# Attention A: row sums of the exponentials by a VectorE reduction instead of ScalarE accumulators

## The chip, the cores and the metric

The kernel runs on one core of a Trainium2 chip. The core has five engines with instruction queues of their own: TensorE (matrix products, PE in the profile, with PEld for its weight loads), VectorE (DVE), ScalarE (ACT), GpSimd (POOL) and SyncE (SP, which here issues DMAs). They meet only at semaphores. The metric is the time of one execution on the device in microseconds (us), taken as the median of several runs.

## What is computed

The reference is one layer in four parts, each behind a layer norm and added to the residual x (2 x 1024 tokens of 512): attention A, a mixture of experts, attention B, the same mixture of experts again. The change lies in attention A, in the softmax:

```python
x = conv(inputs, conv_w) + conv_b; q, k, v = split(x)             # W = 128 each, blocks of 128 tokens
qh, kh, vh = (einsum('btd,dhe->bthe', a, w) + b for q, k, v)      # 16 heads of 64
scores = einsum('bqhe,bkhe->bhqk', qh * scale, kh), causal mask
p = softmax(scores, axis=-1)
o = einsum('bhqk,bkhe->bqhe', p, vh); o = einsum('bqhe,hed->bqd', o, wo) + bo
return o.reshape(N, L, W) @ proj_w + proj_b
```

## The kernel before

The 2048 tokens are four groups of 512, and a group is four blocks of 128. A step handles four heads (HPS) of one block, so a group has 16 steps (STEPS) and the stage 64. `attention_a_stage` writes one program for each engine; in each, `group(i, last)` runs over the slots u = 0 to STEPS + DRAIN. The first three groups run in a loop, the last is written out. A slot does different parts of several steps at once: TensorE makes the scores of steps u and u+1 in every even slot (L585, `score_pair`), the product vo of values and output weights of step u (L605, through the helper lines L65 to L67), the transposes of the probabilities of step u-3 (L620) and the product of probabilities and vo of step u-4 (L631). Every fourth step ends a block, and the output projection (L643) follows two slots later. In slots 16 to 19 (`proj_at`) TensorE also projects the queries and keys of the next group, four products a slot.

The other engines of a step:

- VectorE adds the mask to the scores (L469, out of PSUM into `prob`), takes the row maxima of four heads (L471), then waits for the four exponentials of the step before (L474), makes the reciprocals of that step's row sums (L478) and last the shift of its own step (L481). What comes next in a slot is work for other steps: the low halves of the next group's inputs (`split`, L452, helper L82) in slots 14 and 17, the key copies (`k_out`, L459) in slots 16 to 19, the output's addition to x (L506), and in the last group one statistics operation a slot for the next layer norm (`entry.stat`, L493, helper L746).
- ScalarE copies vo of step u out of PSUM (L395; it waits for that product and for the value product of step u-4), the turned probabilities of step u-3 (`probT`, L403), and then makes the four exponentials of step u in place (L412), one for each head, because each head has a bias column of its own in `shift`. Each also writes its row sum into `sums`, which in the profile is an instruction of its own, ACTIVATION_READ_ACCUMULATOR. Query copies (`q_out`, L386) and the high halves of the next inputs (L374, helper L77) come in between.
- GpSimd waits for the reciprocals of a step and multiplies `prob` by them (L548). Between steps it adds pieces of other weights (`head_sum`, L530 and L536), and before each group it adds the projection bias to the group's whole x (L542, 128x2048).

The order of the work is that of these programs: each engine's queue is in order, and the waits (`wait_ge`) are placed by hand. `prob` has four buffers, `sums`, `rsum`, `shift` and `probT` two each. No DMA takes part in a step.

Of the kernel before, what the change touches and what calls it, by code (L numbers as in the profile page):

```python
# [10 lines left out]
ACT = mybir.ActivationFunctionType  # L11
ALU = mybir.AluOpType
AX_X = mybir.AxisListType.X
# [17 lines left out]
STEPS = GT * BLOCK_STEPS  # L31
SCALE_A = EA ** -0.5
# [42 lines left out]
def take_hi(act, hi, src):  # L75

    return act.activation(hi, src, ACT.Copy)  # L77
# [226 lines left out]
def attention_a_stage(nc, psum, sem, x_sb, ident, qkvT, pre, entry, dram):  # L304
    with ExitStack() as ctx:
        def buf(name, shape, dt=F32):
# [13 lines left out]
        shift = buf("shift", [P, 2, HPS])  # L320
        prob = buf("prob", [P, 4, HPS, P])
        sums = buf("sums", [P, 2, HPS])
# [2 lines left out]
        oT = buf("oT", [P, 2, P])  # L325

        names = ("w_hi w_lo vo_made vo_hi vo_lo bias_made bias_ready hi lo vhi vlo projected qh kh scored "
                 "masked max_ready shift exp_done rsum_ready normed vo_done vo_ready probs_turned probT_ready "
                 "pv_done oT_ready y_done y_added pb_added")
        s = {n: sem("a_" + n) for n in names.split()}  # L330

# [37 lines left out]
        @block.scalar  # L369
        def _(act):  # L370
            act.wait_ge(pre["in"], pre["total"])
            def split(i, o):
                src = qkvT[:, o, ds(i * GROUP, GROUP)]
                take_hi(act, s_hi[:, o, :], src).then_inc(s["vhi"] if o == 2 else s["hi"], 1)  # L374

            for w in range(2):
                take_hi(act, wqk_hi[:, w, :], pre["wqk"][:, w, :]).then_inc(s["w_hi"], 1)
            split(0, 0)
            split(0, 1)
            act.wait_ge(s["bias_made"], 1)  # L380
            act.activation(obias[:, :], psum[:, 0, 0:1], ACT.Identity, bias=pre["bo"][:, 0:1]).then_inc(s["bias_ready"], 1)

            def q_out(i, n):
                t = n // 2
                act.wait_ge(s["projected"], N_PROJ * i + n + 1)
                act.activation(qh[:, t, :], proj_ps(n), ACT.Identity, bias=pre["bq"][:, t:t + 1]).then_inc(s["qh"], 1)  # L386

            def group(i, last):
                for u in range(STEPS + DRAIN):
                    if u < STEPS:  # L390

                        act.wait_ge(s["vo_done"], STEPS * i + u + 1)
                        if u >= 4:
                            act.wait_ge(s["pv_done"], STEPS * i + u - 3)
                        act.activation(vo[:, u % 4, :], vo_ps[u % 2], ACT.Copy).then_inc(s["vo_ready"], 1)  # L395
                    if u in proj_at and not last:
                        q_out(i + 1, proj_at[u][0])
                    if TURN <= u < STEPS + TURN:
                        t = u - TURN
                        act.wait_ge(s["probs_turned"], STEPS * i + t + 1)  # L400
                        if t >= 2:
                            act.wait_ge(s["pv_done"], STEPS * i + t - 1)
                        act.activation(probT[:, t % 2, :], turn_ps[t % 2], ACT.Copy).then_inc(s["probT_ready"], 1)  # L403
                    if u < STEPS:

                        act.wait_ge(s["shift"], STEPS * i + u + 1)
                        if u >= 2:

                            act.wait_ge(s["rsum_ready"], STEPS * i + u - 1)
                        for m in range(HPS):  # L410
                            p = prob[:, u % 4, m, :]
                            act.activation(p, p, ACT.Exp, bias=shift[:, u % 2, m:m + 1], scale=SCALE_A,  # L412
                                           accum_out=sums[:, u % 2, m:m + 1]).then_inc(s["exp_done"], 1)
                    if u == STEPS - 3 and not last:
                        split(i + 1, 0)
                        split(i + 1, 1)
                    if u == STEPS + 1 and not last:
                        act.wait_ge(s["vo_done"], STEPS * i + STEPS)
                        split(i + 1, 2)
                    if u >= PV and is_block_end(u - PV):  # L420
                        b = (u - PV) // BLOCK_STEPS
                        act.wait_ge(s["pv_done"], STEPS * i + u - PV + 1)
                        if b >= 2:
                            act.wait_ge(s["y_done"], GT * i + b - 1)
                        act.activation(oT[:, b % 2, :], out_ps[b % 2][:, 0:P], ACT.Identity,
                                       bias=obias[:, 0:1]).then_inc(s["oT_ready"], 1)
                    if u in proj_at and not last:
                        q_out(i + 1, proj_at[u][2])
                    if u == STEPS and last:
                        entry.root(act, 0, 0, AHEAD_GROUPS[0])  # L430

            for n in range(0, N_PROJ, 2):
                q_out(0, n)
                if n < 2 * BLOCK_STEPS:
                    c = n // 2
                    act.wait_ge(s["vo_made"], c + 1)
                    take_hi(act, vo_hi[:, c, :], psum[:, GT + c, :]).then_inc(s["vo_hi"], 1)
            split(0, 2)
            with act.Fori(0, GROUPS - 1) as i:
                group(i, False)  # L440
            group(GROUPS - 1, True)

        @block.vector
        def _(dve):
# [16 lines left out]
            def group(i, last):  # L461
                for u in range(STEPS + DRAIN + 1):
                    if u < STEPS:
                        scores = score_ps[u % 2].rearrange("p (h k) -> p h k", h=HPS)
                        if u >= 4:

                            dve.wait_ge(s["probs_turned"], STEPS * i + u - 3)
                        dve.wait_ge(s["scored"], STEPS * i + u + 1)
                        dve.tensor_tensor(prob[:, u % 4, :, :], scores, mask, ALU.add).then_inc(s["masked"], 1)  # L469
                        dve.wait_ge(s["masked"], STEPS * i + u + 1)  # L470
                        dve.tensor_reduce(mx[:, u % 2, :], prob[:, u % 4, :, :], AX_X, ALU.max).then_inc(s["max_ready"], 1)  # L471
                    if 1 <= u < STEPS + 1:
                        t = u - 1
                        dve.wait_ge(s["exp_done"], HPS * (STEPS * i + t + 1))  # L474
                        if t >= 2:

                            dve.wait_ge(s["normed"], STEPS * i + t - 1)
                        dve.reciprocal(rsum[:, t % 2, :], sums[:, t % 2, :]).then_inc(s["rsum_ready"], 1)  # L478
                    if u < STEPS:
                        dve.wait_ge(s["max_ready"], STEPS * i + u + 1)  # L480
                        dve.tensor_scalar(shift[:, u % 2, :], mx[:, u % 2, :], -SCALE_A, None, ALU.mult).then_inc(s["shift"], 1)  # L481
                    if u == STEPS - 2 and not last:
                        split(i + 1, 0)
                        split(i + 1, 1)
                    if u == STEPS + 1 and not last:
                        split(i + 1, 2)
                    if u in proj_at and not last:
                        k_out(i + 1, proj_at[u][1])
                        k_out(i + 1, proj_at[u][3])
                    if last:  # L490

                        if u < GT * AHEAD_GROUPS[0]:
                            entry.stat(dve, u)  # L493
                        elif u == GT * AHEAD_GROUPS[0]:
                            entry.moments(dve, 0, AHEAD_GROUPS[0])
                        elif u == STEPS + 2:
                            entry.reciprocal(dve, 0, 0, AHEAD_GROUPS[0])
                        elif STEPS + 3 <= u < STEPS + 3 + GT:
                            entry.norm(dve, u - STEPS - 3)
                    if u > Y and is_block_end(u - Y - 1):  # L500
                        b = (u - Y - 1) // BLOCK_STEPS
                        dve.wait_ge(s["y_done"], GT * i + b + 1)
                        if b == 0:
                            dve.wait_ge(s["pb_added"], i + 1)
                        xt = x_sb[:, ds(GT * i + b, 1), :]
                        dve.tensor_tensor(xt, xt, out_ps[b % 2].unsqueeze(1), ALU.add).then_inc(s["y_added"], 1)  # L506

                dve.wait_ge(s["y_added"], GT * i + GT)
# [1426 lines left out]
```

## Time and profile before

| | |
|---|---|
| median of 3 runs | 1326.3 us (1324.85 to 1327.13) |
| the profiled execution, its time | 1325.74 us |
| its span | 1323.9 us |
| busy: PE, PEld | 1157.7 us (87%), 940.7 us (71%) |
| busy: DVE, ACT, POOL | 763.6 us (58%), 470.7 us (36%), 385.4 us (29%) |

The span is the time between the first and the last instruction of the profiled execution. The shares are means over all stages. Attention A is one of them; it follows the convolution and ends before the first mixture of experts. A matmul counts as busy while it is in the pipe, so a busy PE is not one at its peak.

### The profile page before, as it was taken

The page shows a single profiled execution, that of the slowest core. Times are in us where ns is not written, and L with a number is a line of the kernel's source. Part 1 is how long each engine was busy: PE and PEld are TensorE (multiplying, and loading weights), DVE is VectorE, ACT ScalarE, POOL GpSimd, SP SyncE. Part 2 cuts the span into 40 slices and gives each one's busy share as a digit, 9 for nine tenths or more (in the row PEclk, how much of TensorE's full clock was granted, in tenths as well). Part 3 has the DMA queues.
Part 4 walks back from the last instruction along what each step waited for, and adds up shares of the span by engine and source line. Part 5 has one row for each costly group of instructions (what it writes and reads, how often), then busy time and mean ns, then how long its engine had stood idle before and what let it go on. Part 6 is the DMA issues. An engine that isn't in the chain of part 4 may idle for free. (4 is left out here: it accounts for less than half of the span.)

```text
span 1323.9 us, 19636 instructions
## 1 busy us (share of the span) xinstructions
PE 1157.7 (87%) x6442; PEld 940.7 (71%) x6442; DVE 763.6 (58%) x1407; ACT 470.7 (36%) x1212; POOL 385.4 (29%) x338
## 2 busy tenths in 40 slices
PE   6998999999978799869899999999999998379920
PEld 5887787777755589548788888888888885279910
DVE  6301656565767344468586566666566677645444
ACT  3201787877763444134321212111121102154400
POOL 3001253544420544144021213222132100155246
PEclk9999999999998799879999999999999999679975
DMA  7000020111127676453121112112111003467467
GB/s 290 0 0 32 1 81 10 70 40 40 41 80 291 200 238 200 166 165 99 40 73 47 49 32 64 48 38 57 32 63 32 24 1 123 179 211 241 174 210 250
DMA packets 57370, 133.53 MB, mean 101 GB/s; under 512 B 9799, under 2 KB 10055, under 8 KB 56144
## 3 DMA queue, kind: packets, MB, share of 16 engines
q1 hardware_dynamic: 44656, 98.98, 22.1%
q0 software_dynamic: 12640, 33.58, 8.8%
q8 instruction: 45, 0.74, 0.2%
q14 instruction: 29, 0.24, 0.1%
HBM read 101.06 MB, written 39.32 MB: 106 GB/s over the span
## 5 line engine op out<-in xcount | busy, mean ns | idle before, releaser
L1721 DVE SCALAR_TENSOR_TENSOR x_sb<-psum,h_small,x_sb 128x512 f32<-128x512 f32 x256 | 191.6, 749 | 15.3
L935 POOL DMA_INDIRECT f_xg<-xn,f_idx x94 | 99.5, 1059 | 168.6 <-DVE f_idx L1096 90.0
L1271 PE MATMUL psum<-f_gu,f_xT 128*128 x752 | 108.4, 291 | 0.5
L548 POOL TENSOR_TENSOR a_prob<-a_prob,a_rsum 128x512 f32<-128x512 f32 x64 | 66.7, 1042 | 140.5 <-DVE a_rsum L478 140.1
L65 PE MATMUL psum<-h_q_hi,b_xT_hi 128*128 128x512 f32 x256 | 101.5, 396 | 1.6 <-DVE h_q_lo L82 1.6
L1271 PEld LDWEIGHTS psum<-f_gu,f_xT 128*128 128x128 f32 x752 | 98.7, 205 | 4.7 <-issue 3.0
L67 PE MATMUL psum<-h_q_hi,b_xT_lo 128*128 128x512 f32 x256 | 100.0, 391 | 0.0
L66 PE MATMUL psum<-h_q_lo,b_xT_hi 128*128 128x512 f32 x256 | 99.8, 390 | 0.0
L412 ACT ACTIVATE a_prob<-a_prob,a_shift 128x128 f32<-128x128 f32 x256 | 99.3, 397 | 0.7
L992 ACT ACTIVATE f_xT<-psum 128x512 f32<-128x512 f32 x94 | 55.9, 595 | 85.8 <-PE psum L1256 85.8
L1708 DVE TENSOR_TENSOR spare<-psum,spare 128x512 f32<-128x512 f32 x64 | 44.3, 692 | 69.5 <-PE psum L67 69.5
L1658 ACT ACTIVATE h_small<-h_small 128x4 f32<-128x4 f32 x64 | 13.1, 204 | 198.8 <-DVE h_small L1710 198.8
L1256 PE MATMUL psum<-ident,f_xg 128*128 128x128 f32 x376 | 62.9, 295 | 19.8 <-ACT f_xT L992 11.3
L631 PE MATMUL psum<-a_probT,a_vo 128*128 128x128 f32 x512 | 70.2, 280 | 4.4 <-ACT a_probT L403 2.3
L1256 PEld LDWEIGHTS psum<-ident,f_xg 128*128 128x128 f32 x376 | 50.1, 152 | 33.4 <-issue 12.8
L631 PEld LDWEIGHTS psum<-a_probT,a_vo 128*128 128x128 f32 x512 | 62.3, 191 | 10.9 <-ACT a_probT L403 10.6
L1150 DVE COPY f_yo<-psum 128x512 f32<-128x512 f32 x94 | 62.1, 684 | 12.4 <-PE psum L1297 11.7
L82 POOL TENSOR_TENSOR h_kv_lo<-f_raw,h_kv_hi 128x512 fp32r<-128x512 f32 x14 | 17.8, 1293 | 151.4 <-ACT h_kv_hi L77 151.4
L65 PE MATMUL psum<-c_xnT_hi,c_w_hi 128*128 128x512 f32 x144 | 58.5, 406 | 2.2 <-DVE c_xnT_lo L82 2.2
L67 PE MATMUL psum<-c_xnT_hi,c_w_lo 128*128 128x512 f32 x144 | 57.8, 401 | 0.0
L66 PE MATMUL psum<-c_xnT_lo,c_w_hi 128*128 128x512 f32 x144 | 57.5, 399 | 0.0
L82 DVE TENSOR_TENSOR f_hT_lo<-psum,f_hT_hi 128x512 fp32r<-128x512 f32 (+1 forms) x24 | 16.3, 681 | 70.2 <-ACT f_hT_hi L77 70.2
(231 smaller groups left out, 2855.3 us busy)
## 6 DMA issues: line engine op xcount, KB each, us to landing
y<-f_yo SPq DMA_DIRECT2D x94, 256.0 KB, 2.3
f_raw<-in_wB SPq DMA_DIRECT2D x80, 256.0 KB, 2.7
f_raw<-in_wpT SPq DMA_DIRECT2D x8, 1024.0 KB, 5.2
f_yo<-in_down SPq DMA_DIRECT2D x16, 512.0 KB, 4.9
f_gu<-in_gate_up SPq DMA_DIRECT2D x8, 896.0 KB, 9.5
xn<-f_xg SPq DMA_DIRECT2D x24, 256.0 KB, 3.2
out<-x_sb SPq DMA_DIRECT2D x8, 512.0 KB, 4.1
x_sb<-in_x SPq DMA_DIRECT2D x3, 1024.0 KB, 12.5
```

Of the source, the lines that this page charges most:

```text
L65: pe.matmul(out, w_hi, x_hi, start=first, stop=False)
L66: pe.matmul(out, w_hi, x_lo, start=False, stop=False)
L67: return pe.matmul(out, w_lo, x_hi, start=False, stop=last)
L412: act.activation(p, p, ACT.Exp, bias=shift[:, u % 2, m:m + 1], scale=SCALE_A, accum_out=sums[:, u % 2, m:m + 1]).then_inc(s["exp_done"], 1)
L548: pool.tensor_tensor(p, p, rsum[:, u % 2, :].unsqueeze(2).broadcast_to([P, HPS, P]), ALU.mult).then_inc(s["normed"], 1)
L631: ins = pe.matmul(out_ps[b % 2][:, 0:P], vo[:, t % 4, m * W:(m + 1) * W], probT[:, t % 2, m * P:(m + 1) * P], start=c == 0 and m == 0, sto ...
L935: pool.indirect_dma_start(out=xg[:, j % RING, :], out_offset=None, in_=xn_d, in_offset=bass.IndirectOffsetOnAxis(ap=idx[:, j:j + 1].bitcas ...
L992: act.activation(xTs[:, j % XT, :], xt_ps[j % 2], ACT.Copy).then_inc(s["xTs"], 1)
L1150: dve.tensor_copy(yo[:, j % STORES, :], y_ps[j % 3]).then_inc(s["yo"], 1)
L1256: ins = pe.transpose(xt_ps[j % 2][:, k * P:(k + 1) * P], xg[:, j % RING, k * P:(k + 1) * P], ident[:, :])
L1271: ins = pe.matmul(gu_ps[q % 2][:, j % QUAD, :], xTs[:, j % XT, k * P:(k + 1) * P], gu[:, ds(expert[j], 1), k * PAIR:(k + 1) * PAIR].squeez ...
L1721: dve.scalar_tensor_tensor(xt, psum[:, 4 + r, :], prob[:, t % 2, r:r + 1], xt, ALU.mult, ALU.add).then_inc(s["o_added"], 1)
```

## The change

The exponentials lose their accumulator output. VectorE makes the four row sums of a step with one reduction, after its wait for the step's exponentials and before its reciprocal, and waits for the reduction on a new semaphore, `summed`. Nothing else moves: the reciprocals still start by the semaphore's count, GpSimd and TensorE have the same waits, no DMA is added or taken away.

```diff
         names = ("w_hi w_lo vo_made vo_hi vo_lo bias_made bias_ready hi lo vhi vlo projected qh kh scored "
-                 "masked max_ready shift exp_done rsum_ready normed vo_done vo_ready probs_turned probT_ready "
+                 "masked max_ready shift exp_done summed rsum_ready normed vo_done vo_ready probs_turned probT_ready "
...
                             p = prob[:, u % 4, m, :]
-                            act.activation(p, p, ACT.Exp, bias=shift[:, u % 2, m:m + 1], scale=SCALE_A,
-                                           accum_out=sums[:, u % 2, m:m + 1]).then_inc(s["exp_done"], 1)
+                            act.activation(p, p, ACT.Exp, bias=shift[:, u % 2, m:m + 1], scale=SCALE_A).then_inc(s["exp_done"], 1)
...
                         dve.wait_ge(s["exp_done"], HPS * (STEPS * i + t + 1))
+                        dve.tensor_reduce(sums[:, t % 2, :], prob[:, t % 4, :, :], AX_X, ALU.add).then_inc(s["summed"], 1)
+                        dve.wait_ge(s["summed"], STEPS * i + t + 1)
                         if t >= 2:
 
                             dve.wait_ge(s["normed"], STEPS * i + t - 1)
```

## Rows read from the trace of the kernel before

**Rows 1.** Windows, group 0: start:end, us, busy per engine, PEclk, DMA, GB/s.

```profile
core 0: us, PE busy (x) PEld busy (x) DVE busy (x) ACT busy (x) POOL busy (x), PEclk, DMA share, GB/s
148.00:190.00 42.00, 39.75 (x320) 32.35 (x318) 25.64 (x61) 36.72 (x144) 21.97 (x20) 1.00 0.20 64
```

**Rows 2.** Waits of the stage, 148 to 386 us: total us, times, longest.

```profile
DVE a_rsum L478 <- ACT a_prob L412: 44.8, 49, 2.3
...
PEld psum L631 <- ACT a_probT L403: 10.6, 26, 1.1
...
PE psum L631 <- ACT a_probT L403: 2.3, 5, 0.9
```

**Rows 3.** Timeline, middle of group 1: start us, us, engine, line, operation [idle before].

```profile
226.30 0.18 DVE L478 RECIPROCAL a_rsum<-a_sums 128x4 f32<-128x4 f32 x1 [0.33 <-ACT a_prob L412]
...
226.85 0.60 ACT L395 ACTIVATE a_vo<-psum 128x512 f32<-128x512 f32 x1 [0.58 <-PE psum L631]
...
227.35 0.59 ACT L403 ACTIVATE a_probT<-psum 128x512 f32<-128x512 f32 x1
...
227.99 1.16 PE L631 MATMUL psum<-a_probT,a_vo 128*128 128x128 f32 x8
...
229.49 0.18 DVE L478 RECIPROCAL a_rsum<-a_sums 128x4 f32<-128x4 f32 x1 [1.65 <-ACT a_prob L412]
...
231.41 1.06 PE L631 MATMUL psum<-a_probT,a_vo 128*128 128x128 f32 x8
...
232.57 0.60 ACT L395 ACTIVATE a_vo<-psum 128x512 f32<-128x512 f32 x1 [0.35 <-PE psum L631]
```

**Rows 4.** Timeline, fill of group 1.

```profile
212.15 0.69 DVE L471 TENSOR_REDUCE a_mx<-a_prob 128x4 f32<-128x512 f32 x1
...
212.87 0.17 DVE L481 TENSOR_SCALAR a_shift<-a_mx 128x4 f32<-128x4 f32 x1
...
214.76 0.18 DVE L478 RECIPROCAL a_rsum<-a_sums 128x4 f32<-128x4 f32 x1 [0.38 <-ACT a_prob L412]
...
216.92 0.68 DVE L469 TENSOR_TENSOR a_prob<-psum,p_mask 128x512 f32<-128x512 f32 x1
...
217.66 1.16 PE L585 MATMUL psum<-a_kh,a_qh 64*128 64x128 f32 x16 [0.75 <-DVE a_prob L469]
```

**Rows 5.** Timeline, transition from group 0 to group 1.

```profile
187.65 0.69 DVE L471 TENSOR_REDUCE a_mx<-a_prob 128x4 f32<-128x512 f32 x1
...
188.26 0.17 DVE L478 RECIPROCAL a_rsum<-a_sums 128x4 f32<-128x4 f32 x1
...
194.54 0.18 DVE L478 RECIPROCAL a_rsum<-a_sums 128x4 f32<-128x4 f32 x1 [1.72 <-ACT a_prob L412]
...
195.79 4.61 POOL L542 TENSOR_TENSOR x_sb<-x_sb,p_proj_b 128x2048 f32<-128x2048 f32 x1
...
198.79 2.17 DVE L82 TENSOR_TENSOR a_split_lo<-qkvT,a_split_hi 128x512 fp32r<-128x512 f32 x1 [2.34 <-ACT a_split_hi L77]
...
201.67 0.50 PE L65 MATMUL psum<-a_split_hi,a_wqk_hi 128*128 128x512 f32 x1 [0.32 <-DVE a_kh L459]
```

**Rows 6.** Timeline, fill of the last group.

```profile
339.93 0.67 DVE L469 TENSOR_TENSOR a_prob<-psum,p_mask 128x512 f32<-128x512 f32 x1
...
342.04 0.67 DVE L469 TENSOR_TENSOR a_prob<-psum,p_mask 128x512 f32<-128x512 f32 x1
```

**Rows 7.** Operations on the tile prob: count, ns minimum/median/maximum, first and last start.

```profile
L412 ACT ACTIVATE a_prob<-a_prob,a_shift x256: 384/398/417, 150.6 to 381.1; 128x128 f32<-128x128 f32 x128
L412 ACT ACTIVATION_READ_ACCUMULATOR a_prob<-a_prob,a_shift x256: 185/196/218, 150.9 to 381.4; 128x1 f32 x128
...
L471 DVE TENSOR_REDUCE a_mx<-a_prob x64: 685/686/687, 149.7 to 377.1; 128x4 f32<-128x512 f32 x64
```

**Rows 8.** Timeline, two exponentials of the first step.

```profile
150.59 0.40 ACT L412 ACTIVATE a_prob<-a_prob,a_shift 128x128 f32<-128x128 f32 x1
...
150.90 0.19 ACT L412 ACTIVATION_READ_ACCUMULATOR a_prob<-a_prob,a_shift 128x1 f32 x1
150.99 0.39 ACT L412 ACTIVATE a_prob<-a_prob,a_shift 128x128 f32<-128x128 f32 x1
```

## The prediction

> **What bounds the kernel now.** I read the windows first. The change touches one stage, attention A, whose steps begin at about 148 us. In its first group of sixteen steps TensorE is busy 39.75 of 42 us at the full granted clock, ScalarE 36.72, VectorE 25.64 [rows 1]. So TensorE is the engine to explain, ScalarE is close behind, and VectorE looks half free.
>
> The list of waits says who holds whom. VectorE stands 44.8 us in front of the reciprocal, waiting for the exponentials; TensorE stands 10.6 + 2.3 us in front of the value product, waiting for ScalarE's copy of the turned probabilities (probT) [rows 2]. It would be easy to stop there: ScalarE holds both others, the change shortens ScalarE. So the timeline of two steps in the middle of a group comes next [rows 3]. ScalarE copies vo at 226.85, probT at 227.35; TensorE's product (L631), which waited for it, starts at 227.99, then come the next scores, vo product and transposes, and the next even product at 231.41. When that ends, ScalarE copies the next vo at 232.57. From vo to vo is 5.72 us, and the ring is closed: product, vo, probT, product. The vo copy at 226.85 stood idle 0.58 us for TensorE, so ScalarE was through its exponentials before. **The exponentials are not in this ring.** Neither is VectorE, which idled 1.65 us before one reciprocal of that pair. In the middle of a group the change can shorten nothing and has room for what it adds.
>
> At three kinds of places the ring does not rule. In the **fill** (steps 0 to 3 of each of four groups) TensorE waits for VectorE: the scores of steps 4 and 5 (217.66) stand 0.75 us for the mask of step 3 (216.92), which sits in VectorE's queue behind the reciprocal of step 1, and that one behind the exponentials [rows 4]. In the **transition** between groups (three times) VectorE runs without a gap from the maximum of step 14 to the shift of step 15, and the chain ends at TensorE standing 0.32 us at 201.67 for a key copy of VectorE [rows 5]. In the **last group** VectorE also makes one statistics operation a step and runs without gaps in the fill, 2.11 us a step (339.93 to 342.04) [rows 6].
>
> **The change part by part.** Removed: 256 accumulator reads of 0.196 us on ScalarE [rows 7]. They cover each other in part: an exponential starts at 150.59, its read at 150.90, the next exponential at 150.99 [rows 8]. If the next one starts where the read started, a step's four end 0.36 us earlier: four reads cost 3 x 0.09 plus the tail of the last. ScalarE gains 64 x 0.36 = 23 us, nearly all in the ring's shadow. Bounds: no gain, if the next exponential starts no earlier than now, and 4 x 0.196 = 0.78 a step. I take 0.36, because the read's start shows that the pipe can take an instruction there.
>
> Added: 64 reductions of 128x512 on VectorE. The twin of the new operation is the maximum of the same tile, 0.685 to 0.687 us in all 64 [rows 7]; its spread of 2 ns also says that GpSimd's work beside it does not slow this kind of operation. With the new wait on its own result, the reduction holds the reciprocal back by more than that: from a maximum to the shift that waits for it is 212.15 to 212.87, 0.72 us [rows 4], while to an operation that does not wait for it, it is 187.65 to 188.26, 0.61 us [rows 5]. I take 0.72, since reduction, wait and reciprocal repeat maximum, wait and shift. Behind the waiting reciprocal stand the shift of the next step (ScalarE's exponentials wait for it), the next mask (TensorE's scores wait for its slots) and, on GpSimd, the normalisation. The Trainium skill, "VectorE: DVE Perf Modes", section "The DRAIN you can't avoid", holds that between chained VectorE operations a semaphore costs nothing extra. By that a sum would cost 0.61, and the total below would be 17 x 0.11 = 1.9 us lower; the two distances above speak against it.
>
> *Middle of a group: 0.* Cover: 1.65 + 0.33 us of idle VectorE time per pair in groups 0 to 2 [rows 3] against 1.44 us of new work, with the exponentials 0.36 earlier besides. If that cover were gone, every step would pay 0.72 - 0.36.
>
> *Fill of groups 0 to 2.* Two sums (steps 0 and 1) come ahead of the mask that the scores of step 4 wait for, each behind its exponentials: 2 x (0.72 - 0.36) = 0.72; the 0.38 us that VectorE idled at 214.76 [rows 4] becomes the start of the sum. Rounded up I take 0.75. Bounds: 0 if the exponentials give back as much as the sum costs (4 x 0.196 each), 1.44 if they give back nothing.
>
> *Transition, three times.* VectorE has no gap here, so sums 13, 14 and 15 count in full; only the last waits for exponentials, and returns their 0.36. The reciprocal of step 15 (194.54) comes 3 x 0.72 - 0.36 = 1.80 us later. Behind it GpSimd normalises and starts its big addition (195.79, 4.61 us). VectorE's subtraction of two SBUF tensors at 198.79 takes 2.17 us, where a mask addition of the same size takes 0.68 [rows 4]; it ends at 200.96, 0.56 us after GpSimd's addition does (195.79 + 4.61 = 200.40) [rows 5], so it hangs on that; it moves by the same 1.80, and with it the key copy behind it and TensorE's 201.67. The earlier key copies behind the reciprocal of step 15 move too, and with them TensorE's projections; that shift lies ahead of 201.67 on the same path and adds nothing to the 1.80. Bounds: 0 if all is slack, 3 x 0.72 = 2.16 if the exponentials give nothing back.
>
> *Last group.* Two sums in the gapless fill: 2 x 0.72 = 1.44. After that a step asks 2.11 + 0.72 = 2.83 us of VectorE, against the ring's 5.72 / 2 = 2.86: just covered. At the drain ScalarE runs without a break through the last two steps' exponentials to the last copies, and gives back between 0 and 2 x 0.36; I take 0.4. Net 1.0.
>
> **Sum:** 3 x (0.75 + 1.80) + 1.0 = 8.65, say 8.7 us. Counted otherwise: 17 of 64 sums on the path (3 x 5 + 2), 12.2 us, less ten savings of 0.36. The profiled execution took 1325.7 us for a span of 1323.9, 0.6 under the median of 1326.3. On its own time the sum makes 1334.4, on the median **1335.0**.
>
> **Rivals.** (a) *Everything hides.* For it: 44.8 us of idle time before the reciprocals [rows 2] against 64 x 0.69 = 44 us of new work. Against it: the idle time lies in the middles of the groups, the path in fill and transition. It would give 1326.3.
> (b) *Faster.* TensorE's 12.9 us in front of the value product end on ScalarE [rows 2]. Were the vo and probT copies there held by the exponentials in front of them, 0.36 a step would undo these waits, which are about 0.3 to 0.4 each; less the 8.7 of the other places that is 1326.3 - 12.9 + 8.7 = 1322.1. It decides at one row: the vo copy of the even steps must be released by ScalarE's own queue, but it is released by TensorE after 0.58 us of idling [rows 3].
> (c) *Fill only.* The addition of GpSimd and the key copies have slack that I do not see: 3 x 0.75 + 1.0 = 3.3, 1329.6.
> (d) *The exponentials do not come closer* without their reads: 17 x 0.72 = 12.2, 1338.5.
> (e) *Every step pays*, because exponentials, sum and shift become the ring of the stage: 64 x 0.36 = 23, 1349.3. Against it: the idle 1.65 us [rows 3].
>
> **How the numbers follow.** My forecast gets 0.66, (a) 0.12, (b) 0.06, (c) 0.08, (d) 0.05, (e) 0.03. A difference of 0.2% (2.7 us) is about what a measurement of this kernel can tell from no change. Slower by more: forecast, (c), (d) and (e), 0.82; within: (a), 0.12; faster by more: (b), 0.06. The range runs from 1329.0, just under (c), to 1339.5, which takes in (d) and one microsecond if VectorE, at 2.83 of 2.86 us a step, falls behind in the last group. It holds the forecast, (c) and (d), 0.79.
>
> **What would show it.** Right: no reads, exponentials 0.30 us apart; 64 reductions of about 0.69 us with the reciprocal 0.72 after each start; pairs in the middle of a group still 5.7 us apart; the scores of steps 4 and 5 standing some 1.5 us instead of 0.75; GpSimd's big additions, one in each transition, 2.5 us further apart than now; the key copy and TensorE's wait behind the subtraction later by 1.8; the stage's end later by about 8.7, and everything behind it unchanged. Wrong: middle pairs that are shorter (b) or longer (e) than 5.7; additions whose distance grew by only 0.75 (c) or not at all (a); exponentials still 0.39 apart (d); a gain or loss in the stages behind attention A, which I have at zero.

## The result and the profile after

The changed kernel takes 1332.2 us, the median of five runs (1331.45 to 1333.86), against 1326.3 us before (1324.23 to 1327.69): 1.0048 times as long, 95% interval 1.0034 to 1.0063. It is slower by 5.9 us. The profiled execution took 1331.45 us for a span of 1329.7, that is 5.8 us more than the span before. In a later comparison the same kernel gave 1.0049 (e9 below). All ratios in this text are those on record and not quotients of the two medians, from which they differ by up to 0.0008 (here the quotient is 1.0044).

Over the whole span VectorE is busy 806.2 us instead of 763.6, ScalarE 451.8 instead of 470.7, TensorE 1158.1 instead of 1157.7. By these three lines nothing should happen: neither of the two engines that changed is near its limit. So the windows of the stage come first, the same view as [rows 1]: start:end, us, busy time per engine (count), granted clock.

```profile
core 0: us, PE busy (x) PEld busy (x) DVE busy (x) ACT busy (x) POOL busy (x), PEclk, DMA share, GB/s
148.00:190.00 42.00, 39.59 (x316) 32.01 (x317) 33.51 (x75) 32.18 (x87) 21.25 (x20) 1.00 0.18 58
148.00:388.00 240.00, 222.53 (x1608) 177.24 (x1609) 188.62 (x389) 170.73 (x430) 110.12 (x90) 1.00 0.13 40
```

In group 0 VectorE went from 25.64 us to 33.51 and ScalarE from 36.72 to 32.18, and TensorE stayed where it was. The load has moved, and the granted clock is 1.00 through the stage, so the clock has no part in this. The list of waits of the stage (us in total, times, longest) shows the other side of [rows 2]:

```profile
ACT a_vo L395 <- PE psum L632: 27.1, 41, 1.9
DVE a_sums L474 <- ACT a_prob L412: 16.7, 20, 1.4
...
ACT a_prob L412 <- DVE a_shift L482: 10.8, 15, 1.4
PEld psum L632 <- ACT a_probT L403: 9.7, 26, 1.0
PE psum L586 <- DVE a_prob L468: 9.2, 8, 2.2
```

VectorE's 44.8 us in front of the exponentials shrank to 16.7, now in front of the new sums, while TensorE's time in front of the value product moved little: 9.7 us in front of its weight loads and 1.1 us in front of the product itself, 10.8 together, against 10.6 + 2.3 = 12.9 before. Of ScalarE's gain hardly anything reached it. The exponentials now wait for VectorE's shift, and scores wait up to 2.2 us for its masks.

The operations on the tile prob (ns minimum/median/maximum) answer to [rows 7]: the reads are gone, and the new reduction at L474 costs what its twin costs.

```profile
L412 ACT ACTIVATE a_prob<-a_prob,a_shift x256: 384/396/407, 150.7 to 388.2; 128x128 f32<-128x128 f32 x128
L470 DVE TENSOR_REDUCE a_mx<-a_prob x64: 685/686/687, 149.8 to 385.2; 128x4 f32<-128x512 f32 x64
L474 DVE TENSOR_REDUCE a_sums<-a_prob x64: 674/685/689, 152.0 to 388.7; 128x4 f32<-128x512 f32 x64
```

**The fill.** Timeline of group 0's first steps (start, us, engine, line, operation [idle before]; dots stand for rows left out):

```profile
150.69 1.28 ACT L412 ACTIVATE a_prob<-a_prob,a_shift 128x128 f32<-128x128 f32 x4 [0.15 <-DVE a_shift L482]
...
152.00 0.69 DVE L474 TENSOR_REDUCE a_sums<-a_prob 128x4 f32<-128x512 f32 x1
...
152.72 0.18 DVE L479 RECIPROCAL a_rsum<-a_sums 128x4 f32<-128x4 f32 x1
...
152.81 0.14 DVE L482 TENSOR_SCALAR a_shift<-a_mx 128x4 f32<-128x4 f32 x1
...
152.99 1.28 ACT L412 ACTIVATE a_prob<-a_prob,a_shift 128x128 f32<-128x128 f32 x4 [0.54 <-DVE a_shift L482]
...
155.90 1.16 PE L586 MATMUL psum<-a_kh,a_qh 64*128 64x128 f32 x16 [1.17 <-DVE a_prob L468]
```

Four exponentials now cover 1.28 us. With the median of 0.396 us for the last one, the three starts before it are (1.28 - 0.396) / 3 = 0.295 us apart, where [rows 8] had 0.40. Then follow sum, reciprocal 0.72 us later, shift 0.09 later, and the next exponentials, which waited 0.54 us for it. In the fill, exponentials, sum and shift have become a ring of 2.30 us a step (150.69 to 152.99), and the scores at its end stand 1.17 us.

**The transition.** The same stretch as [rows 5]:

```profile
188.71 0.68 DVE L474 TENSOR_REDUCE a_sums<-a_prob 128x4 f32<-128x512 f32 x1
...
189.42 0.18 DVE L479 RECIPROCAL a_rsum<-a_sums 128x4 f32<-128x4 f32 x1
...
189.68 1.56 POOL L549 TENSOR_TENSOR a_prob<-a_prob,a_rsum 128x512 f32<-128x512 f32 x1 [2.28 <-DVE a_rsum L479]
...
194.59 1.28 ACT L412 ACTIVATE a_prob<-a_prob,a_shift 128x128 f32<-128x128 f32 x4 [1.43 <-DVE a_shift L482]
...
196.03 0.67 ACT L386 ACTIVATE a_qh<-psum,p_bq 128x512 f32<-128x512 f32 x1
...
196.62 0.18 DVE L479 RECIPROCAL a_rsum<-a_sums 128x4 f32<-128x4 f32 x1
...
196.75 0.51 PE L65 MATMUL psum<-a_split_hi,a_wqk_hi 128*128 128x512 f32 x1 [0.64 <-ACT a_qh L386]
...
197.88 4.58 POOL L543 TENSOR_TENSOR x_sb<-x_sb,p_proj_b 128x2048 f32<-128x2048 f32 x1
...
200.25 2.76 DVE L82 TENSOR_TENSOR a_split_lo<-qkvT,a_split_hi 128x512 fp32r<-128x512 f32 x1 [2.09 <-ACT a_split_hi L77]
...
203.72 0.50 PE L65 MATMUL psum<-a_split_hi,a_wqk_hi 128*128 128x512 f32 x1 [0.94 <-DVE a_kh L458]
```

The reciprocal of step 15 moved from 194.54 to 196.62, GpSimd's addition from 195.79 to 197.88, TensorE's wait from 201.67 to 203.72, all by 2.05 to 2.09 us. Of that 0.45 had come about earlier (the mask of step 14 moved from 186.93 to 187.38). There is one more wait than before: TensorE at 196.75, for a query copy of ScalarE that stands behind the exponentials of step 15.

**Where the 5.9 us are.** Cut at the starts of the score products, the stage falls into fills (scores of step 0 to those of step 4), middles (4 to 14), transitions (14 to step 0 of the next group), the drain (from the last step 14 to the start of the last addition to x). In us, all from the timelines:

| kernel | 3 fills | last fill | 4 middles | 3 transitions | drain | stage |
|---|---|---|---|---|---|---|
| before | 22.26 | 8.24 | 121.61 | 73.17 | 15.31 | 240.59 |
| after | 24.20 | 9.55 | 121.18 | 77.72 | 14.85 | 247.50 |
| difference | +1.94 | +1.31 | -0.43 | +4.55 | -0.46 | +6.91 |

The rest of the span behind the stage took 934.4 us against 935.6 before. In the profiles of the experiments this rest scatters between 932.5 and 938.2 without a pattern, so the change lies in the stage; the 1.2 us by which the time rose less than the stage are scatter of that rest.

### The profile page after: what moved, and what is told of

It is laid out like the page before. It is cut to its first block and busy times, and to the rows that moved or that the text cites. A ratio compares the mean times of both kernels' runs of the same rounds, so it can differ in the third digit from the quotient of the medians.

```text
span 1329.7 us, 19444 instructions
## 1 busy us (share of the span) xinstructions
PE 1158.1 (87%) x6442; PEld 939.6 (71%) x6442; DVE 806.2 (61%) x1471; ACT 451.8 (34%) x956; POOL 385.2 (29%) x338
## 5 line engine op out<-in xcount | busy, mean ns | idle before, releaser
L412 ACT ACTIVATE a_prob<-a_prob,a_shift 128x128 f32<-128x128 f32 x256 | 81.5, 395 | 11.4 <-DVE a_shift L482 10.8
L1257 PE MATMUL psum<-ident,f_xg 128*128 128x128 f32 x376 | 61.8, 291 | 20.8 <-ACT f_xT L993 12.2
```

Of the source, the lines that this page charges most:

```text
L1257: ins = pe.transpose(xt_ps[j % 2][:, k * P:(k + 1) * P], xg[:, j % RING, k * P:(k + 1) * P], ident[:, :])
```

## The experiments

**Each half alone.** e1 drops the reductions, so that only ScalarE's half is left; e2 keeps the accumulators and makes the reductions besides.

```diff
 # e1, against the changed kernel
+            dve.memset(sums[:, :, :], 64.0).then_inc(s["summed"], 1)
+            dve.wait_ge(s["summed"], 1)
...
-                        dve.tensor_reduce(sums[:, t % 2, :], prob[:, t % 4, :, :], AX_X, ALU.add).then_inc(s["summed"], 1)
-                        dve.wait_ge(s["summed"], STEPS * i + t + 1)
 # e2, against the changed kernel
+        spare_sums = buf("spare_sums", [P, 2, HPS])
...
-                            act.activation(p, p, ACT.Exp, bias=shift[:, u % 2, m:m + 1], scale=SCALE_A).then_inc(s["exp_done"], 1)
+                            act.activation(p, p, ACT.Exp, bias=shift[:, u % 2, m:m + 1], scale=SCALE_A,
+                                           accum_out=sums[:, u % 2, m:m + 1]).then_inc(s["exp_done"], 1)
...
-                        dve.tensor_reduce(sums[:, t % 2, :], prob[:, t % 4, :, :], AX_X, ALU.add).then_inc(s["summed"], 1)
+                        dve.tensor_reduce(spare_sums[:, t % 2, :], prob[:, t % 4, :, :], AX_X, ALU.add).then_inc(s["summed"], 1)
```

> Left out: the row sums (the reciprocals are taken of a constant), so no accumulator reads on ScalarE and no reductions on VectorE. My theory: the exponentials are off the ring of the middle, so the saved 23 us of ScalarE time show only in the fills of groups 0 to 2 (2 x 0.35 each), in the transitions (0.36 each) and in the last drain (0.4): 4 to 5 us faster than before, middle pairs at 5.7 us. Rival b (TensorE's 12.9 us of waits for probT end on the exponentials): 12 us or more faster, middle pairs near 5.4 us. Rival d (exponentials stay 0.39 apart): no change.

> Accumulators kept, and the reductions with their waits made besides, into a tile that nobody reads. My theory: 17 of the 64 sums lie on the path at 0.65 to 0.72 us each, 11 to 12 us slower than before; with the run of the exponentials alone it adds up to the change's 6. Rival a (idle VectorE hides them): no change. Rival e (every step pays): 64 x 0.72, some 46 us slower.

e1: 1322.15 us against 1325.15, ratio 0.9976 (0.9964 to 0.9989). 64 x 0.36 = 23 us of ScalarE's time bought 3 us: the stage is 3.40 us shorter, 0.44 in each of the first three fills, 0.43 in each transition, 0.46 in the drain, 0.32 in all four middles, nothing in the last fill. That is less than the 4 to 5 us expected, because a fill gains 0.44 and not 0.70. e2: 1339.2 us, ratio 1.0108 (1.0090 to 1.0125); the stage is 14.75 us longer, where 11 to 12 were expected. The fills cost 1.37 us each and the transitions 1.94, against 0.65 and 1.52 in the changed kernel. The two halves don't add up (-3.40 + 14.75 = 11.35, not 6.91). Some 3.2 us of the gap are a loss that only e2 has, in two of the middles, where the granted clock fell (last section). The other part is that the exponentials' saving is worth more once a sum waits for them: in a fill 0.44 us without the sums (e1) and 1.37 - 0.65 = 0.72 with them.

**The sums in part.** The list names the steps whose sums VectorE makes; the others keep the accumulators.

```diff
+        BY_VECTOR = list(range(2, 13))        # e3; e4: [0, 1]; e5: [13, 14, 15]
...
-                            act.activation(p, p, ACT.Exp, bias=shift[:, u % 2, m:m + 1], scale=SCALE_A).then_inc(s["exp_done"], 1)
+                            act.activation(p, p, ACT.Exp, bias=shift[:, u % 2, m:m + 1], scale=SCALE_A,
+                                           accum_out=None if u in BY_VECTOR else sums[:, u % 2, m:m + 1]).then_inc(s["exp_done"], 1)
...
-                        dve.tensor_reduce(sums[:, t % 2, :], prob[:, t % 4, :, :], AX_X, ALU.add).then_inc(s["summed"], 1)
-                        dve.wait_ge(s["summed"], STEPS * i + t + 1)
+                        if t in BY_VECTOR:
+                            dve.tensor_reduce(sums[:, t % 2, :], prob[:, t % 4, :, :], AX_X, ALU.add).then_inc(s["summed"], 1)
+                            dve.wait_ge(s["summed"], len(BY_VECTOR) * i + BY_VECTOR.index(t) + 1)
```

> The change only in steps 2 to 12 of each group (44 of 64 steps); the other steps keep their accumulators. My theory: the middles hide it, within 1 us of before. Rival (the cost is the same in every step): 44/64 of 6.4, that is 4.4 us slower.

> The change only in steps 0 and 1 of each group (8 of 64 steps). My theory: the fill's share, 0.6 to 0.75 us in groups 0 to 2 and 1.3 to 1.4 in the last, 3.2 us slower than before. Rival (the cost is the same in every step): 8/64 of 6.4, 0.8 us.

> The change only in steps 13 to 15 of each group (12 of 64 steps). My theory: the transition's share, 1.35 to 1.8 us three times, less 0.4 at the last drain, 3.7 to 5 us slower than before. Rival (the cost is the same in every step): 12/64 of 6.4, 1.2 us.

| | time, before beside it | ratio (95%) | 3 fills | last fill | 4 middles | 3 transitions | drain | stage |
|---|---|---|---|---|---|---|---|---|
| e3 | 1325.45, 1325.15 | 1.0002 (0.9993 to 1.0011) | 22.26 | 8.24 | 121.18 | 73.02 | 15.31 | 240.01 |
| e4 | 1327.63, 1325.15 | 1.0020 (1.0006 to 1.0035) | 24.15 | 9.55 | 121.14 | 73.11 | 15.31 | 243.26 |
| e5 | 1329.09, 1324.56 | 1.0027 (1.0013 to 1.0041) | 22.26 | 8.23 | 121.67 | 78.06 | 14.84 | 245.06 |

This separates the places cleanly. 44 of the 64 sums (e3) cost nothing: the fills are unmoved to the hundredth. Eight sums (e4) reproduce the fills of the changed kernel, twelve (e5) its transitions and its drain. The three stages differ from before by -0.58, +2.67 and +4.47 us, together 6.56; the middles' gain of some 0.45 is in both e3 and e4, and counted once the sum is 7.0 against 6.91 for the whole change. Rival (a) falls with e4 and e5, (b) with e1, whose four middles gain 0.32 us together, (c) with e5, (e) with e3. (d) falls with the 0.295 us between the exponentials. e2, where they stay apart, shows what it would have cost: without the 3.2 us of the clock 11.6, against the 12.2 of (d).

**GpSimd's addition cut into four.** Is it GpSimd's addition that carries the transition's delay to TensorE? e6 (changed kernel) and e7 (kernel before) spread it over steps 1, 3, 5 and 7 of the same group. Beside it the wait of L506's additions counts to GT * i + GT.

```diff
-                xg = x_sb[:, GT * i:GT * (i + 1), :]
-                pool.tensor_tensor(xg, xg, pre["proj_b"][:, :].unsqueeze(1).broadcast_to([P, GT, DM]), ALU.add).then_inc(s["pb_added"], 1)
...
+                    if u in (1, 3, 5, 7):
+                        xt = x_sb[:, GT * i + u // 2, :]
+                        pool.tensor_tensor(xt, xt, pre["proj_b"][:, :], ALU.add).then_inc(s["pb_added"], 1)
```

> The changed kernel with GpSimd's big bias addition (4.6 us in each transition) cut into four tiles and made in steps 1, 3, 5 and 7 of its own group. My theory: VectorE's subtraction hangs on that addition, and so do the key copies and TensorE; without it the subtraction takes some 0.7 instead of 2.8 us and TensorE's wait of 0.94 us behind it goes, so 0.9 to 1.5 us less in each of three transitions, some 2 to 4 us slower than before instead of 6. Rival (the delay comes through the key copies behind the reciprocal of step 15 alone): as the changed kernel, 6 us slower than before.

> The kernel before with the same cutting of the bias addition. My theory: TensorE's wait of 0.32 to 0.76 us in each transition goes, 1 to 2 us faster than before. Rival: the four small additions delay normalisations or shifts in the middle, no change or slower.

e6: 1326.78 us, ratio 1.0017 (1.0002 to 1.0032); e7: 1322.2, ratio 0.9978 (0.9964 to 0.9993), both against 1324.56. These times hold more than the transitions: both stages also begin over 3 us earlier, at 144.57 and 144.01 instead of 147.84 and 147.75 (last section). So that e6 fell into the 2 to 4 us expected is in part luck, and the transitions are read from the timelines. In e6 the subtraction is as short as a mask addition, and TensorE does not wait behind it:

```profile
193.60 0.51 PE L65 MATMUL psum<-a_split_hi,a_wqk_hi 128*128 128x512 f32 x1 [0.65 <-ACT a_qh L386]
...
197.09 0.69 DVE L82 TENSOR_TENSOR a_split_lo<-qkvT,a_split_hi 128x512 fp32r<-128x512 f32 x1 [2.09 <-ACT a_split_hi L77]
```

The three transitions take 74.22 us in e6 and 71.52 in e7, 1.17 less each than in the changed kernel and 0.55 less than in the kernel before. So with the addition out of the way the change still costs 2.70 us, 0.90 in each transition; with it, 1.52. **Two waits carry the delay.** The 0.64 us in front of ScalarE's query copy is there in both changed kernels and in neither kernel without the change. The key copy's wait, 0.94 instead of 0.32 us, is there only with the big addition: 0.62 more, which is 1.52 - 0.90. The query copy stands behind the exponentials of step 15, these behind that step's shift, and it behind sums 13 and 14: two sums less the exponentials' own saving, 2 x 0.65 - 0.36 = 0.94. The third sum, of step 15, is paid only behind GpSimd's addition.

**The parts that cost nothing, together, and the change once more.** e8 is e3 with the addition cut as in e7. e9 is the changed kernel unaltered.

> The change only in steps 2 to 12 of each group, together with the bias addition cut into four tiles in steps 1, 3, 5 and 7. My theory: the two parts lie in different places and add up: the stage starts 3 to 4 us earlier and is 1 us shorter than before, 3 to 5 us faster in all. Rival (the small additions block VectorE's shifts once the reductions fill its gaps): no faster than before.

> The changed kernel once more, for its time and the length of the stages behind attention A. My theory: attention A takes 247.5 us from its first scores to its last addition to x as in the first profile, 6.9 more than before, and the 934.4 us behind it differ from the 935.6 of before only by the scatter of that part. Rival: the stages behind gain from the change, so that they stay 1 us shorter than before.

e8: 1321.42 us against 1323.78, ratio 0.9974 (0.9959 to 0.9989), faster than both kernels; 3 to 5 us had been expected, the medians differ by 2.4 and the interval reaches from 1.5 to 5.4. It can't be told from e7, so the gain is the cut addition's; the sums on VectorE add none that can be measured. e9: 1330.56, ratio 1.0049 (1.0031 to 1.0067), with fills of 24.15 us, transitions of 77.93, a stage of 247.67 and 935.1 us behind it. The shorter rest in the first profile was scatter.

## Why the prediction was right, and where it was not

The forecast of 1335.0 was 2.8 us above the 1332.2 measured. Its sign was right, and so were the places of the cost, the fills and the transitions; every term came out higher than measured. For the stage it had 8.65 us; the profile has 6.91. What is left of the 2.8 us is mainly the scatter behind the stage, 1.2 us.

- **Middle, forecast 0:** it holds, by e3. The steps there stay under the ring of value product and copies. Unforeseen is a gain of 0.43 us, of which below.
- **Fill, forecast 0.75:** measured 0.65 (1.94 / 3), in e4 0.63. The ring is now 2.30 us a step, exponentials to exponentials. Before, the second step's exponentials already came 2.03 us after the first's (150.59 to 152.62), because a vo copy of ScalarE lay between them (152.15); so a sum takes the place of that copy too, and this step pays 0.27, not 0.36. The rest is the rounding up from 0.72. The row that was to show it was off: the scores stand 1.17 us instead of some 1.5 (0.73 before in this group), since TensorE's transposes ahead of them wait as well, for GpSimd's normalisation, and come 0.23 us later against 0.09 for the product in front of them (154.07 and 153.70, before 153.84 and 153.61).
- **Last fill, forecast 1.44:** measured 1.31. This is the term to see a sum's price in, as VectorE has no gap there. Against 2.11 us in [rows 6] a step now takes (VectorE's rows, then TensorE's next scores)

```profile
346.69 0.67 DVE L468 TENSOR_TENSOR a_prob<-psum,p_mask 128x512 f32<-128x512 f32 x1
347.40 0.69 DVE L470 TENSOR_REDUCE a_mx<-a_prob 128x4 f32<-128x512 f32 x1
348.01 0.68 DVE L474 TENSOR_REDUCE a_sums<-a_prob 128x4 f32<-128x512 f32 x1
348.72 0.18 DVE L479 RECIPROCAL a_rsum<-a_sums 128x4 f32<-128x4 f32 x1
348.81 0.14 DVE L482 TENSOR_SCALAR a_shift<-a_mx 128x4 f32<-128x4 f32 x1
348.86 0.69 DVE L747 BATCH_NORM_STATS2 f_stats<-x_sb 128x6 f32<-128x512 f32 x1
349.46 0.67 DVE L468 TENSOR_TENSOR a_prob<-psum,p_mask 128x512 f32<-128x512 f32 x1
350.19 1.16 PE L586 MATMUL psum<-a_kh,a_qh 64*128 64x128 f32 x16 [2.23 <-DVE a_prob L468]
```

  2.77 us (346.69 to 349.46), 0.66 more, not 0.72. The reciprocal does come 0.71 us behind the sum, as forecast from maximum and shift. But the operations behind it stand closer: reciprocal to shift 0.09 us, shift to statistics 0.05, where the same step of the kernel before has

```profile
341.24 0.17 DVE L478 RECIPROCAL a_rsum<-a_sums 128x4 f32<-128x4 f32 x1
341.36 0.17 DVE L481 TENSOR_SCALAR a_shift<-a_mx 128x4 f32<-128x4 f32 x1
341.44 0.69 DVE L746 BATCH_NORM_STATS2 f_stats<-x_sb 128x6 f32<-128x512 f32 x1
```

  0.12 and 0.08. So the wait costs 0.10 us at its place, and 0.06 come back right behind it. The Trainium skill, "VectorE: DVE Perf Modes", section "The DRAIN you can't avoid", measured on a chain of eight copies that a semaphore after each one costs nothing extra. The trace does not agree at the instruction that waits (0.71 us, against 0.61 from the maximum to the sum in front of it); over the whole step the 0.66 lies between the 0.61 of that rule and the 0.72 forecast.
- **Transition, forecast 1.80: the step that was mis-sized.** Measured 1.44, 1.47 and 1.64 (4.55 / 3 = 1.52); e5 alone 1.63. Up to the named wait the sum was close: TensorE at 203.72 is 2.05 - 0.45 = 1.60 us late, which is 2 x 0.65 + 0.71 - 0.36 = 1.65 with the price as measured in place of 0.72 for every sum. A further 0.16 was won back where the next scores wait for their key copy (0.33 us before, 0.17 after). What the prediction did not see is that the delay takes two roads: it took the earlier copies for the same path as GpSimd's addition. They are not. Over half of the delay, 0.90 us, would have stayed without that addition. The sum did not suffer from this, as the longer road sets the total; what it misjudged is what taking one road away is worth. The big additions came 2.0 us further apart (258.11 - 195.79 before, 262.21 - 197.88 after), where 2.5 were forecast.
- **Drain, forecast -0.4:** measured -0.46.

The terms were too large by 0.31 (fills), 0.85 (transitions), 0.13 (last fill), 0.06 (drain) and 0.43 (middles), together 1.78, which is the stage's difference of 1.74 up to rounding.

**Left open:** the 0.43 us in the middles. The pair of steps from slot 10 to 12 took 6.00 us in group 0 before, 5.82 and 5.81 in groups 1 and 2, and 5.72 in all groups after. The vo copy that begins the longer pair came 0.38 us (group 0), 0.19 and 0.18 us behind its product's end instead of 0.10, though ScalarE stood idle in front of it. The changed kernel, e1, e3, e4, e6, e8 and e9 have the short pair, e2, e5 and e7 the long one; e4 keeps the accumulators in those very steps, so the reads there are not the cause. What tells the two sets apart is the number of instructions that ScalarE executes in a group from its first vo copy to that one: 98 in the kernel before, e2, e5 and e7, 58 to 90 in the others. In the last group, whose code is written out behind the loop, the copy is on time in every run. That points at ScalarE's instructions and not at VectorE's work; by what mechanism is not shown.

## What to carry to other kernels

A move of work from a busier to an idler engine is priced at the fill, the hand-over and the drain, not by mean shares: here 44 of 64 sums were free, and the other 20 cost some 7 us. Look there for the queue without gaps, count each new operation between the start of the one and the start of the next, and give back what the other engine saves only where it is waited for. Where two roads lead from the delayed instruction to the waiting one, price each for itself; cutting one of them in an experiment shows the other.

## What the runs showed besides

**Two engines on the same memory, one way and the other.** GpSimd's big addition stretches VectorE's subtraction to 2.76 us, which takes 0.69 in e6. The kernel before has the same thing ahead of the stage, unseen in the prediction:

```profile
124.90 4.53 POOL L542 TENSOR_TENSOR x_sb<-x_sb,p_proj_b 128x2048 f32<-128x2048 f32 x1 [102.16 <-POOLq L88]
...
126.05 5.60 DVE L82 TENSOR_TENSOR a_wqk_lo<-p_wqk,a_wqk_hi 128x1024 fp32r<-128x1024 f32 x2 [50.81 <-ACT a_wqk_hi L77]
```

In e7 the same two subtractions need less than half:

```profile
125.67 2.36 DVE L82 TENSOR_TENSOR a_wqk_lo<-p_wqk,a_wqk_hi 128x1024 fp32r<-128x1024 f32 x2 [50.81 <-ACT a_wqk_hi L77]
...
144.01 1.16 PE L586 MATMUL psum<-a_kh,a_qh 64*128 64x128 f32 x16 [1.44 <-DVE a_split_lo L82]
```

The first scores start at 144.01 instead of 147.75, which is most of e7's gain; its transitions are 1.65 us shorter together, and the small additions cost 0.33 us in each of the first three fills. The 1 to 2 us expected of e7 counted the transitions alone. It goes the other way too: GpSimd's normalisation at 189.68, begun 0.04 us after a subtraction of VectorE, took 1.56 us, not the usual 1.04. At the same place in the kernel before the normalisation began first (188.50, the subtraction at 188.59): there it took 1.04 us and the subtraction 1.50. The sums, with one input, stay within 674 to 689 ns beside all this. The Trainium skill, "SBUF — State Buffer", section "Who interferes with whom", states both: an operation of VectorE with two inputs in SBUF contends with GpSimd's reads, a reduction never does, and the order of issue decides who waits. The trace agrees.

**The clock.** In e2, and in no other of these profiles, the granted clock fell in the middles. Windows, columns as above:

```profile
215.00:223.00 8.00, 5.47 (x42) 3.76 (x38) 6.53 (x14) 5.38 (x22) 1.58 (x2) 1.00 0.00 0
223.00:228.00 5.00, 4.91 (x32) 4.33 (x33) 4.06 (x11) 3.73 (x16) 2.97 (x4) 0.66 0.00 0
228.00:240.00 12.00, 11.82 (x96) 9.96 (x95) 8.45 (x20) 11.12 (x42) 6.42 (x6) 1.00 0.20 47
```

and in its timeline

```profile
223.09 1.23 PE L588 MATMUL psum<-a_kh,a_qh 64*128 64x128 f32 x16 [1.54 <-DVE a_prob L470]
...
225.69 1.06 PE L623 MATMUL psum<-ident,a_prob 128*128 128x128 f32 x4
...
228.59 0.60 PE L623 MATMUL psum<-ident,a_prob 128*128 128x128 f32 x4
```

After a fill in which TensorE was busy 5.47 of 8 us, with a wait of 1.54 us at its end, the mean of the next 5 us is 0.66, between full speed (2.4 GHz) and the lower level (1.2 GHz), and the four transposes take 1.06 us instead of 0.60. It fell again behind the fill of group 3. The middles of these two groups took 1.57 and 1.59 us longer than before, those of groups 0 and 2 0.09 and 0.08. Yet behind the fills of groups 0 and 2, which are as long as that of group 1, the clock stayed at full speed, and so it did in the changed kernel, whose last fill ends with the same wait as that of e2 (2.23 us at 350.19, 2.22 in e2). What decided is not shown, and a forecast of e2 from queue times alone could not contain it.
